# Joins of both kinds in turn, the keys' products of chunks five and seven behind the gate product, one tap moved

**Profile.** One profiled execution on the slowest core, in us unless ns is written; L12 is line 12 of the kernel. 1 busy time (PEld: TensorE's weight loads), 2 busy tenths in 40 slices (PEclk: granted clock), 3 DMA queues, 4 the chain that ended last, 5 costly groups with the idle time before them and its releaser, 6 DMA issues. The chain is left out here.

```text
span 2797.6 us, 50301 instructions
## 1 busy us (share of the span) xinstructions
PE 2553.6 (91%) x18018; PEld 1770.0 (63%) x18018; DVE 1810.9 (65%) x3628; ACT 1513.1 (54%) x3303; POOL 1636.9 (59%) x3447
## 2 busy tenths in 40 slices
PE   6898866799999999999999999999999999997797
PEld 3454643577777777777776777777777777765343
DVE  5674544677777777777677777777777776763233
ACT  4451424466666666666565666666666655652222
POOL 0681433666667666666666666676666666663101
PEclk9998978899999999999999999999999999999899
DMA  1000001111121111111111112111111111110000
GB/s 63 1 1 31 1 15 42 50 43 54 42 70 50 54 58 42 50 43 50 43 50 43 54 39 61 55 54 63 45 50 43 50 43 50 43 54 5 31 8 23
DMA packets 99158, 116.22 MB, mean 42 GB/s; under 512 B 74592, under 2 KB 77536, under 8 KB 90464
## 3 DMA queue, kind: packets, MB, share of 16 engines
q1 hardware_dynamic: 98336, 112.75, 13.0%
q10 hardware_dynamic: 576, 0.26, 0.0%
HBM read 101.20 MB, written 2.88 MB: 37 GB/s over the span
## 5 line engine op out<-in xcount | busy, mean ns | idle before, releaser
L1435 PE MATMUL psum<-x,d_w 128*128 128x512 f32 x1024 | 495.9, 609 | 27.2 <-DVE d_cv L1866 12.5
L1388 POOL TENSOR_TENSOR d_inv<-d_inv,d_prod 128x126 f32<-128x126 f32 (+22 forms) x992 | 364.5, 367 | 77.7
L1384 POOL TENSOR_TENSOR d_prod<-d_inv,d_blk 128x126 f32<-128x126 f32 (+22 forms) x992 | 349.5, 352 | 77.6 <-DVE d_blk L1955 2.3
L1435 PEld LDWEIGHTS psum<-x,d_w 128*128 128x128 f32 x1024 | 188.9, 195 | 173.8 <-issue 136.7
L1697 ACT ACTIVATE d_Und<-psum,d_sc 128x128 f32<-128x128 f32 x448 | 139.7, 364 | 281.3 <-PE psum L1485 281.3
L1901 DVE SCALAR_TENSOR_TENSOR d_rest<-psum,d_mine,d_V 128x128 f32<-128x128 f32 x448 | 136.1, 346 | 206.8 <-PE psum L1544 206.6
L1444 PE MATMUL psum<-d_wz,x 128*128 128x256 f32 x1024 | 268.1, 384 | 0.1
L1866 DVE SCALAR_TENSOR_TENSOR d_cv<-psum,d_taps,d_cv 128x1023 f32<-128x1023 f32 (+2 forms) x192 | 243.6, 1269 | 19.7 <-ACT d_cv L1728 18.4
L1475 PE MATMUL psum<-d_yq,d_wo 128*128 128x512 f32 x520 | 244.4, 603 | 0.8 <-ACT d_yq L1683 0.8
L1913 DVE SCALAR_TENSOR_TENSOR d_S<-d_S,d_mine,psum 128x128 f32<-128x128 f32 x384 | 115.9, 344 | 189.7 <-PE psum L1499 189.7
L1689 ACT ACTIVATE d_z<-psum 128x256 f32<-128x256 f32 x256 | 97.7, 381 | 201.5 <-PE psum L1444 199.9
(11 more groups left out here) (288 smaller groups left out, 5956.2 us busy)
## 6 DMA issues: line engine op xcount, KB each, us to landing
d_G<-rows SPq DMA_DIRECT2D x32, 1024.0 KB, 5.2
d_qe<-rows SPq DMA_DIRECT2D x32, 1024.0 KB, 4.7
d_w<-in_w_heads SPq DMA_DIRECT2D x17, 512.0 KB, 3.7
d_inv<-seed SPq DMA_DIRECT2D x32, 256.0 KB, 2.6
d_TT<-d_TTc SPq DMA_DIRECT2D x128, 64.0 KB, 2.3
d_wz<-in_w_gates SPq DMA_DIRECT2D x16, 256.0 KB, 3.3
d_wo<-in_w_out SPq DMA_DIRECT2D x16, 256.0 KB, 2.6
x<-in_x SPq DMA_DIRECT2D x2, 1024.0 KB, 6.1
```

What stands on the lines that cost most here:

```text
L1384: pool.tensor_tensor(prod, T[:, 0:m, j:j + 1].to_broadcast([P, m, w]), mid(A[:, j, j + 1:], m), ALU.mult).then_inc(solve_step, 1)
L1388: pool.tensor_tensor(T[:, 0:m, j + 1:], T[:, 0:m, j + 1:], prod, ALU.add).then_inc(solve_step, 1)
L1435: mm = pe.matmul(wide[:, j * W:(j + 1) * W], t.w[:, kt, w * P:(w + 1) * P], x[:, kt, b * L + j * W:b * L + (j + 1) * W], start=kt == 0, st ...
```

**Starting point.**

| | before |
|---|---|
| median of 3 runs | 2802.44 us |
| the profiled execution, its own time | 2799.3 us |
| its span in the profile | 2797.6 us |
| granted TensorE clock, mean | 0.971 |
| PE busy | 2553.6 us (91%) |
| DVE busy | 1810.9 us (65%) |
| POOL busy | 1636.9 us (59%) |
| ACT busy | 1513.1 us (54%) |

**Reference program.**

```python
mixed = silu(conv(hidden @ W_qkv))            # 4 taps; q, k, v
attn = inverse of (I + lower(k_beta k^T * decay))   # triangular, by forward substitution
v_corr, k_cd = attn @ v_beta, attn @ (k_beta * exp(g))
def chunk_step(st, j):
    v_new = vc - kcd @ st
    out_c = exp(gc) * (qc @ st) + intra @ v_new
    st = st * exp(gc_last) + k_dec^T @ v_new
    return st, out_c
y = norm(core * silu(hidden @ W_z)) @ W_out
```

**Modification.** TensorE: the keys' products of chunks 5 and 7 are issued at the end of the chunk before, straight behind the gate product; the first output projection (`o0`) goes from behind chunk seven's output product to before it; the `t64` joins of units 0 to 7 go from before chunk seven's output product to behind it, and alternate there with the `x64` joins of units 8 to 15. ScalarE: the copy of the second `x64` result comes after 6 exponentials and not after 10. VectorE: tap 1 of stage 2 goes from the end of chunk four to behind the taking of chunk five's keys, and the adding of `o0` from behind the copy of the first `t64` result to before it.

```diff
--- before.py
+++ after.py
@@ -1486,6 +1486,13 @@
                                        start=True, stop=True)
                     mm.then_inc(news, 1)
 
+                def see_keys(c):
+
+                    pe.wait_ge(state_ready, z["state_ready"] + c)
+                    if c > 1:
+                        pe.wait_ge(rest_ready, z["rest_ready"] + c - 1)
+                    pe.matmul(pair(banks[2]), cut(key(b), c), flat(t.S[:, :, :]), start=True, stop=True).then_inc(keys_seen, 1)
+
                 def queries(c):
 
                     pe.wait_ge(gated, z["gated"] + c)
@@ -1537,11 +1544,8 @@
                     piece(0, 2)
                     piece(0, 3)
                 for c in range(1, NC):
-                    if scan:
-                        pe.wait_ge(state_ready, z["state_ready"] + c)
-                        if c > 1:
-                            pe.wait_ge(rest_ready, z["rest_ready"] + c - 1)
-                        pe.matmul(pair(banks[2]), cut(key(b), c), flat(t.S[:, :, :]), start=True, stop=True).then_inc(keys_seen, 1)
+                    if scan and c not in (5, 7):
+                        see_keys(c)
                     if follow and c == 1:
                         turn_v(0)
                     if follow and c == 2:
@@ -1574,18 +1578,16 @@
                     if scan:
                         inverse(c)
                         queries(c)
+                    if scan and c == 7:
+                        moved(pe, "yt0")
+                        moved(pe, "yt1")
+                        since(pe, wo_in, z["wo_in"] + (16 if load_wo else 0))
+                        project("o0", 0)
                     if follow and c == 1:
                         turn_v(1)
                     if conv and c in (2, 4, 6):
                         for i in (0, 1) if c == 2 else (2, 3):
                             piece(c // 2, i)
-                    if follow and c == 7:
-                        pe.wait_ge(back_in, z["back_in"] + 16 * NB32)
-                        moved(pe, "y32")
-                        pe.wait_ge(x_moved, z["x_moved"] + 2)
-                        for u in range(8):
-                            mm = t64(banks[5], u)
-                        mm.then_inc(joined, 1)
                     if past and c == 3:
                         turn_y("pyt1", 1, 1)
                     if scan:
@@ -1594,6 +1596,8 @@
                         output(c)
                         if c < NC - 1:
                             gate(c + 1)
+                        if c in (4, 6):
+                            see_keys(c + 1)
                     if follow and c == 1:
                         turn_v(2)
                     if conv and c == 4:
@@ -1644,16 +1648,16 @@
                         pe.wait_ge(y_normed, z["y_normed"] + first + 1)
                         for i in range(2):
                             turn_y(f"yt{i}", 0, i)
-                    if scan and c == 7:
-                        moved(pe, "yt0")
-                        moved(pe, "yt1")
-                        since(pe, wo_in, z["wo_in"] + (16 if load_wo else 0))
-                        project("o0", 0)
                     if follow and c == 7:
                         if scan:
                             pe.wait_ge(news_moved, z["news_moved"] + NC)
+                        pe.wait_ge(back_in, z["back_in"] + 16 * NB32)
+                        moved(pe, "y32")
+                        pe.wait_ge(x_moved, z["x_moved"] + 2)
                         for u in range(8):
+                            tm = t64(banks[5], u)
                             mm = x64(banks[3], 8 + u)
+                        tm.then_inc(joined, 1)
                         mm.then_inc(joined, 1)
                     if scan and c == 7:
                         project("o1", 1)
@@ -1839,13 +1843,13 @@
                     if conv and c == 7:
                         act.wait_ge(ngc_ready, z["ngc_ready"] + 1)
                         act.wait_ge(masked, z["masked"] + 1)
-                        exps(0, U // 2).then_inc(G_ready, 1)
-                        act.wait_ge(masked, z["masked"] + 2)
-                        exps(U // 2, U // 2 + 2)
+                        exps(0, U // 2 - 2)
                     if follow and c == 7:
                         move_x64(1, banks[3])
                     if conv and c == 7:
-                        exps(U // 2 + 2, U).then_inc(G_ready, 1)
+                        exps(U // 2 - 2, U // 2).then_inc(G_ready, 1)
+                        act.wait_ge(masked, z["masked"] + 2)
+                        exps(U // 2, U).then_inc(G_ready, 1)
 
         @block.vector
         def _(dve):
@@ -1981,6 +1985,8 @@
                         dve.tensor_copy(TT(o)[0:64, 8 * i:8 * i + 8, 64:128],
                                         bank[0:64, :].rearrange("p (u i) -> p u i", i=64)).then_inc(t_moved, 1)
 
+                    if conv and c == 5:
+                        tap(2, 1)
                     if conv and c in (1, 3, 5, 7):
                         tap(c // 2, 1 if c < 5 else 2)
                     if follow and c == 5:
@@ -1995,12 +2001,14 @@
                         next_state(c)
                     if scan:
                         gate_y(c)
+                    if scan and c == 7:
+                        add("o0", 0, b * L)
                     if conv and c in (1, 3):
                         tap(c // 2, 2)
                     if conv and c == 3:
                         tap(1, 3)
-                    if conv and c in (4, 6):
-                        tap(c // 2, 1)
+                    if conv and c == 6:
+                        tap(3, 1)
                     if follow and c == 3:
                         dve.wait_ge(grams, z["grams"] + 3)
                         weigh(1, 0, PT(o)).then_inc(PT_ready, 1)
@@ -2018,8 +2026,6 @@
                         guess(t.roots[:, :], t.sums[:, :]).then_inc(guessed, 1)
                     if follow and c == 7:
                         move_t64(0, banks[5])
-                    if scan and c == 7:
-                        add("o0", 0, b * L)
                     if conv and c == 7:
                         tap(3, 3)
```

**After the run.** Change in run time: -1.2%.

| | before | after |
|---|---|---|
| median of 3 runs | 2802.44 us | 2767.01 us (2766.98 to 2769.82) |
| ratio of the runs | | 0.9878, 95% interval 0.9865 to 0.9892 |
| profiled execution, its own time | 2799.3 us | 2769.82 us |
| its span | 2797.6 us | 2768.1 us |
| granted TensorE clock, mean | 0.971 | 0.969 |

A forecast was written before the change was run, and what follows sets the result against it. TensorE was taken to bound the kernel, VectorE close behind mid-pass; -1.07 - 0.80 + 0.79 = -1.1 us a pass, by 31 passes -34 us, gave about 2768 us; predicted 2769 us, range 2745 to 2799.

The forecast's parts named there:

- the overlap: 64-column joins: two groups on opposite quarters of the array, issued in turn, take the time of one, saving 1.07 us a pass.
- The wait of 0.80 us at chunk seven's inverse product: Chunk seven: with the keys' product ahead of joins and transposes, the remainder is ready in time, saving 0.80 us a pass.
- The loss at chunk five: Chunk five: VectorE idles for the keys, making TensorE's keys for chunk six later; costs 0.79 us a pass in the sum.
- ScalarE's slack: Pass's end: about a microsecond of slack behind ScalarE's exponentials, an estimate, which shouldn't take the gain back.

**Why the prediction was right.**

**What made the kernel faster: the joins of 64 columns.** A pass has four groups of eight such products, each group a single kind on one quarter of TensorE's array, alone between full-width products at 1.07 us each. In each of 31 passes the change puts two of them, which use opposite quarters, in one place and issues them in turn: both are through in 1.08 us. With the work at chunk seven alone changed (these joins, the first output projection moved ahead of the output product, and the orders on ScalarE and VectorE that go with them), and nothing done to the keys or the tap, the kernel took 2764.99 us against 2806.34 us before; the whole change took 2767.50 us on the same chip. The prediction put 1.07 us a pass, 33 us, on the overlap; the place gave 1.26 us, 39 us by the trace and 41 us by the run times. The overlap itself is 1.06 us of that. The other 0.20 us wasn't in the sum: two groups stood between full-width products in two places and now do so in one, and the full-width product just ahead of a group, or just behind one, takes about 0.1 us longer up to the next (the queries' product took 0.54 us ahead of a group and 0.45 us ahead of the projection; the output product took 0.55 us behind a group). That the change of width is what costs these tenths was not tried by itself, and a product that follows a wait shows nearly the same (0.52 us for the inverse product behind its wait, 0.44 us without). The Trainium skill's page "TensorEngine Tiling (Array Packing)", section "Key Properties", says that different tiles can work in parallel and that a change of tiling mode drains the engine. This case's traces agree with the first, at 1.08 us for two groups; the tenths beside a group fit the second and don't prove it.

**Alternation or nearness?** With the two kinds in the same place but one behind the other, the two groups took 1.83 us, and the kernel was 25 us slower than in turn. So about 0.75 us of the overlap needs the alternation, and this run shows it. About 0.3 us comes from standing side by side: at the seam three records of each kind ran together.

**The wait of 0.80 us at chunk seven's inverse product.** With the keys' product moved ahead of the joins and transposes, this wait was forecast to go, and it went: the inverse product comes 0.95 us earlier behind the gate product. That is more than the wait, as the idle time counts from the end of the record before, and without a wait the next product starts some 0.16 us before that end (0.60 us long, 0.44 us apart). The term was mis-sized in its net. The projection, moved up behind the queries, now stood 0.29 us in wait for ScalarE's copy of its input, so 0.66 us a pass was left. With chunk seven's keys' product put back alone, the kernel was 24 us slower by the run times, 20 us by this count.

**The loss at chunk five.** It was forecast at 0.79 us a pass, from VectorE idling for the early keys with its tap behind them. The trace has 0.74 us of idle, a new state 0.81 us late on VectorE, and 0.82 us of delay at chunk six's keys; with chunk five as it was the kernel took 2744.43 us, by the ratios 24 us less than the changed one. So the mechanism was right. What the forecast didn't name is a second, shorter chain beneath it: the early product pushes the transposes that stood in its place 0.43 us back, ScalarE's copy and squares of their result follow, and they stand ahead of the scaled copy that the state product waits for. With only the tap put back, and the keys' product left early, the kernel took 2752.92 us, 8.5 us above the one with all of chunk five put back. So this half of the change works against the other, and the same diff without it would have been the better one.

**The sum.** -1.07 - 0.80 + 0.79 = -1.1 us a pass was forecast; the terms were -1.26, -0.66 and +0.82, which is -1.10, and the traces show -1.11. The 0.19 us by which the joins brought more and the 0.14 us by which the early keys brought less stand against each other. That the time, 2767.01 us for a forecast of 2769, is closer than its terms is luck.

**ScalarE's slack.** The prediction took about a microsecond of slack at the pass's end as enough. It was, and barely: before the change ScalarE waited 0.27 us there for the gate product. After it, ScalarE's last table load ends at 1366.23, about a microsecond behind the gate product's end, and the first state product of the next pass comes 4.96 us behind the gate product where it came at 4.92 us. So about 0.04 us is lost, and the slack is used up.

**What to carry to other kernels.**

Where small products use different rows and columns of the array, put them in one place and issue the kinds in turn; look for start times 0.01 us apart, and for PE's busy time falling with the count of records unchanged. An early product isn't free when engines behind it run in fixed order: set its moved start against when each consumer would be free, and against what the work it displaces feeds. Where a change bundles several moves, read each one's stretch between two fixed products in both traces; here one move of three lost 24 us where another had gained 41 us.

**What was not expected of the hardware.**

Here TensorE overlapped two neighbouring groups on opposite quarters by itself, but only at the seam: of 16 records of a kind, three ran beside three of the other, and the two groups took 1.83 us where they took 1.08 us in turn. And a full-width product beside a 64-wide group took about 0.1 us longer (0.54 us for 0.45 us), which is small beside a group's 1.07 us but counts where groups stand singly between full-width work.
